# Dispatch of a mixture-of-experts layer: row copies and places issued one tile ahead of their scatter

### What is the reference?

```python
x = x + mamba(layernorm(x))
x = x + cross_attention(layernorm(x), ctx_1024)
xf = layernorm(x).reshape(4096, 256)
shared = silu(xf @ sh_gate_w) * (xf @ sh_up_w) @ sh_down_w
topk_idx, w = route(xf, router_w, e_bias)          # 8 of 64 experts
order = argsort(topk_idx.reshape(-1), stable=True)
sorted_x = xf[order // 8]                          # the dispatch
g, u = ragged_dot(sorted_x, gate_w), ragged_dot(sorted_x, up_w)
o = ragged_dot(silu(g) * u, down_w) * w[order]
out = x + shared + zeros.at[order // 8].add(o)
```

### What does the change do?

The copies and the places of tile `j + 1` are issued at the step at which tile `j` is scattered; at the first such step those of tile 0 are issued ahead of them. GpSimd's program, the three buffers and all waits inside `d_copies` and `d_places` stay as they are.

```diff
@@ ScalarE, the loop over STEPS
                 if chunk_at(i, R_LOGITS) is not None:
                     r_scores(chunk_at(i, R_LOGITS))
-                if sent_at(i) is not None:
-                    d_copies(sent_at(i))
+                if i == SENT[0]:
+                    d_copies(0)
+                if sent_at(i) is not None and sent_at(i) + 1 < TILES:
+                    d_copies(sent_at(i) + 1)
@@ VectorE, extras(i)
                         if part == r_weights and chunk_at(i, offset) == CHUNKS - 1:
                             r_tables()
-                if sent_at(i) is not None:
-                    d_places(sent_at(i))
+                if i == SENT[0]:
+                    d_places(0)
+                if sent_at(i) is not None and sent_at(i) + 1 < TILES:
+                    d_places(sent_at(i) + 1)
```

### What does the profiler show before the change?

The page is one execution under the profiler, slowest core; times in us unless marked ns, Lnnn a source line. Parts: engine busy times, 40 slices in busy tenths (PEclk is TensorE's granted clock), DMA queues, the critical chain, the costliest instruction groups (busy, mean ns, idle before and its releaser), DMA issues.

```text
span 2292.3 us, 40975 instructions
## 1 busy us (share of the span) xinstructions
PE 1914.6 (84%) x9016; PEld 1282.5 (56%) x9017; DVE 1694.3 (74%) x3756; ACT 1179.0 (51%) x2134; POOL 1223.6 (53%) x905
## 2 busy tenths in 40 slices
PE   6993789898998988998989879985999998999700
PEld 2331446555555655666877645554777766777500
DVE  5796999999998999975698866212666655665488
ACT  3676677686776867764666642322333332333200
POOL 0000888786877879751136765664555554555400
PEclk9996899999999999999998879997999998999855
DMA  4244322312132121319942252224676667555487
GB/s 137 118 168 189 106 78 68 97 47 97 43 100 84 57 98 47 97 54 330 339 160 80 93 166 76 95 97 145 184 213 172 193 200 211 172 150 149 166 312 281
DMA packets 167590, 324.91 MB, mean 142 GB/s; under 512 B 21667, under 2 KB 112805, under 8 KB 156453
## 3 DMA queue, kind: packets, MB, share of 16 engines
q1 hardware_dynamic: 88260, 168.14, 22.8%
q10 hardware_dynamic: 51552, 78.65, 11.9%
q0 software_dynamic: 27648, 76.58, 9.1%
HBM read 173.61 MB, written 149.69 MB: 141 GB/s over the span
## 4 chain that ended last, share of the span: by engine, by line
PE 55%; DVE 20%; issue 9%; ACT 6%; DMA 5%; POOL 2%; ACTq 1%; DVEq 1%; SPq 0%; POOLq 0%
PE psum L1304 12%; DVE arena L1485 8%; PE psum L1316 7%; PE psum L1059 6%; PE psum L1026 5%; PE psum L1242 3%; PE psum L1297 3%; DMA arena<-d_outs 3%; PE psum L967 2%; DVE arena L1502 2%; PE psum L970 2%; ACT arena L726 2%; PE psum L1075 2%; PE psum L1310 2%; ACT psum L753 2%
## 5 line engine op out<-in xcount | busy, mean ns | idle before, releaser
L1485 DVE TENSOR_TENSOR_SCAN arena<-psum,arena 128x512 f32<-128x512 f32 x512 | 622.1, 1265 | 39.9 <-ACT psum L753 32.0
L598 POOL TENSOR_TENSOR arena<-arena 128x2048 f32<-128x2048 f32 x128 | 580.5, 4536 | 0.1
L636 POOL DMA_INDIRECT d_outs<-arena x320 | 307.0, 960 | 293.5 <-DVE arena L1818 194.8
L753 ACT ACTIVATE psum<-arena,a_neg 128x512 f32 (+1 forms) x512 | 350.4, 689 | 127.0 <-DVE arena L1485 123.4
L1026 PEld LDWEIGHTS psum<-s_ident,arena 128*128 128x128 f32 x2048 | 244.9, 145 | 304.2 <-ACT arena L726 115.1
L1059 PE MATMUL psum<-arena,s_ident 128*128 128x512 f32 x768 | 407.7, 614 | 0.0
L1026 PE MATMUL psum<-s_ident,arena 128*128 128x128 f32 x2048 | 314.6, 285 | 72.1 <-ACT arena L726 54.7
L1304 PE MATMUL psum<-arena 128*128 x1280 | 336.6, 386 | 13.3 <-DMA arena<-in_experts 11.4
L629 POOL DMA_INDIRECT d_rows<-arena,s_ct x256 | 248.2, 970 | 134.2 <-issue 82.5
L726 ACT ACTIVATE arena<-psum,s_ct 128x512 f32<-128x512 f32 x384 | 259.3, 676 | 53.4 <-PE psum L1026 40.7
L1809 DVE TENSOR_TENSOR arena<-arena,psum 128x128 f32<-128x128 f32 x320 | 92.1, 288 | 205.7 <-ACT arena L900 205.7
(11 more groups left out here) (210 smaller groups left out, 2801.0 us busy)
## 6 DMA issues: line engine op xcount, KB each, us to landing
d_rows<-arena SPq DMA_DIRECT2D x40, 1056.0 KB, 12.3
arena<-d_rows ACTq DMA_DIRECT2D x320, 132.0 KB, 2.3
arena<-d_bc SPq DMA_DIRECT2D x128, 256.0 KB, 3.2
arena<-d_outs ACTq DMA_DIRECT2D x32, 1024.0 KB, 7.2
arena<-in_experts SPq DMA_DIRECT2D x64, 384.0 KB
arena<-d_delta SPq DMA_DIRECT2D x9, 1024.0 KB, 4.8
arena<-d_xc SPq DMA_DIRECT2D x9, 1024.0 KB, 8.0
arena<-d_sz SPq DMA_DIRECT2D x9, 1024.0 KB, 7.1
```

Of the source, the lines that this page charges most:

```text
L598: nc.gpsimd.tensor_tensor(c_dbx[:, n % 2, :].rearrange("p (g t) -> p g t", g=DG), c_u[:, c % 2, :].rearrange("p (g t) -> p g t", g=DG), b, ...
L636: pool.indirect_dma_start(d_outs, bass.IndirectOffsetOnAxis(ap=e_idx[b], axis=0), e_o[b], None).then_inc(e_st[b], 16)
L753: nc.scalar.activation(psum[:, DA + g % DA_BANKS, :], c_delta[:, c % 2, g * CHUNK:(g + 1) * CHUNK], ACT.Exp, scale=a_neg[:, g, n:n + 1]).t ...
L1485: nc.vector.tensor_tensor_scan(c_h[:, n % HSLOTS, g, :], psum[:, DA + g % DA_BANKS, :], c_dbx[:, n % 2, g * CHUNK:(g + 1) * CHUNK], c_carr ...
```

### What were the times without the change?

| quantity | before |
|---|---|
| time, median of 3 | 2288.6 us |
| the profiled execution's own time | 2294.24 us |
| span of its profile | 2292.3 us |
| TensorE busy, share of the span | 84% |
| VectorE, ScalarE, GpSimd busy | 74%, 51%, 53% |
| mean granted TensorE clock | 0.922 of full speed |
| first and last scatter of the dispatch start | 1178.6 us, 1564.0 us |

### What did the forecast say?

The prediction took GpSimd's scatters, 10.1 us a tile, to bound the stage's end; -11.9 us there and +1.9 us for a second copy gave -10, or -8 with a pause: 2279.6 us, between 2275.5 and 2286.5.

### Did it help?

About level: a run takes 0.36% less time than it did.

| | before | after |
|---|---|---|
| time, median of 12 runs each | 2288.5 us | 2279.6 us |
| ratio after / before, 95% interval | | 0.9964 (0.9955 to 0.9972) |
| span of the profile | 2292.3 us | 2277.3 us |
| busy TensorE, VectorE, ScalarE, GpSimd | 84%, 74%, 51%, 53% | 84%, 74%, 52%, 54% |
| mean granted TensorE clock | 0.922 | 0.924 |

The change makes the kernel 0.36% faster: the ratio is worth 8.2 us, between 6.4 and 10.3. The two profiled spans lie 15.0 us apart, more than that. 6.8 us of it were there before anything of the change had run (the first copy starts at 1168.08 us against 1174.92), and such a difference between two executions says nothing of the change. So the stages are compared by stretches that begin and end at the same work in both.

What follows compares the result with a forecast made beforehand.

Steps and rivals of the forecast that it cites:

- the prediction's two sums: Whole kernel: -11.9 + 1.9 = -10 us, or -8 us if a 2.4 us pause in the scatters comes back.
- Four tiles in place of five: End of the dispatch: after ScalarE's copy ending at 1511.8 us, four tiles of scatters remain, not five; 11.9 us off.
- 2.4 us pause: Inside tile 27's scatters: if this odd pause returns in another tile, the end gains about 10 us, not 11.9.
- No new wait for a buffer: Shared stage: copies two tiles apart take 11.5 us a tile against 10.1, so the scatter two tiles back has ended.
- The way to a slower kernel: Attention: waits for scatters two tiles back stop ScalarE and VectorE, 1.26 us at 14 sends, 18 us; slower 0.07.
- The moved places "add nothing": Before 1512 us: waits for VectorE's places and the slot tables go, but this adds nothing to the gain.
- The second copy costs 1.9 us: First sending step: ScalarE makes one more copy of 1.89 us, counted in full as delaying everything behind it.

### Why was the prediction right in time, and which of its steps weren't?

The main cause of the measured outcome: the end of the dispatch is ScalarE's copy of one late tile plus the scatters of the tiles behind it, 10.1 us each. One tile ahead leaves four tiles in place of five, and the last scatter starts 18.8 us after the last gate of the shared expert in place of 31.0. That is 12.2 us, of which attention gives back about 3. The time fell by 8.2 us by the ratio. The forecast, 2279.6 us, stood 9 us under the time before, halfway between the prediction's two sums, 10 us off and 8 us off.

For each kernel, two stretches of its profile, set beside its measured time. "To the last gate" begins at the softmax reduction that follows the step of tile 0, and ends at the shared expert's last gate (us; sums from two decimals):

| written one tile ahead | to the last gate | last gate to last scatter | sum of both, against before | measured by the ratio (95%) |
|---|---|---|---|---|
| nothing (before) | 354.1 | 31.0 | | |
| copies and places | 357.0 | 18.8 | -9.3 | -8.2 (-10.3 to -6.4) |
| copies alone | 353.6 | 24.5 | -7.1 | -6.0 (-8.5 to -3.4) |
| places alone | 353.7 | 31.0 | -0.5 | -0.2 (-2.3 to 1.8) |
| both, up to tile 14 only | 355.6 | 31.0 | +1.4 | +0.2 (-2.3 to 2.5) |
| both, from tile 15 only, one step with two copies | 356.4 | 18.8 | -10.0 | -8.5 (-11.2 to -5.7) |
| the same, tile 15 written at a free step | 353.9 | 18.9 | -12.4 | -13.0 (-16.0 to -10.1) |
| both, tile 0 one step earlier still | 362.2 | 18.9 | -4.1 | -6.2 (-8.7 to -3.7) |

All sums lie in the measured intervals. Each is from one profile of its kernel. How rough that is for the size of a loss in attention, two of them show: the whole change and the kernel that is ahead up to tile 14 only run the same instructions through attention, and took 125.0 and 128.8 us for it.

**Four tiles in place of five.** The prediction put the end of the scatters 11.9 us earlier, by the 0.96 us of a scatter and the 0.30 us between two. It was 12.2. It also left room for the 2.4 us pause inside a tile to come back; it didn't, in any tile.

**No new wait for a buffer.** The writers now wait for the scatter two tiles back. The prediction held that this one would have ended, and in the changed kernel neither ScalarE nor VectorE stood still for a scatter. Before, each had done so once, for 1.6 and 2.3 us. The way to a slower kernel that it named, engines stopped in order by that wait, wasn't taken.

**The moved places "add nothing".** This step failed. The prediction took the waits for places and tables as lying before the chain enters, so that their removal was worth nothing. Removed alone, they are indeed worth nothing (2286.1 us against 2287.4). But with the copies moved alone the kernel gained only 6.0 us, since tile 20's scatters waited 12.75 us, until the slot tables and then the tile's places were done, and GpSimd stayed behind up to the end. 5.7 us of the stage's 12.2 need both parts: with the copies moved alone the last scatter starts 24.5 us after the last gate. The prediction's start times for the whole change were right only because both moved.

**The second copy costs 1.9 us.** This step failed too. The prediction found ScalarE going straight on from the copy to the eviction for attention and put the whole copy on the path. With only the copies ahead, doubled copy included, the next softmax reduction starts 3.9 us after the first copy, exactly as before, and the stretch to the last gate is 353.6 us against 354.1. In the whole change the reduction starts 4.2 us after it, 0.3 more. Slack took the copy up; ScalarE being busy on both sides of an instruction doesn't put it on the critical path. The cost hangs on the step: where a kernel made its two copies at the first step of the shared expert, the gate behind them came 1.8 us later, which is the whole copy.

**In its place: attention slows when scatters run earlier beside it.** This, 2.9 us in the table, is what stood where the 1.9 us was expected. So the sum of -10 came close to the profile's -9.3 by luck in this term: a cost that wasn't there stood for one that the prediction didn't have. The stretch between the first and the last softmax reduction took 121.4 to 122.1 us in all five kernels that leave the scatters of attention at or near their old times (before; copies alone; places alone; both from tile 15 on, in two forms), and 125.0, 128.8 and 130.3 us in the three with copies and places ahead in attention. In none of the eight did an engine wait in attention for one of GpSimd's additions or scatters, so it is not a wait for a semaphore of GpSimd's. Two things are seen in it. The first is on VectorE. Its timeline in the changed kernel, at the moments of the layer norm:

```profile
1259.31 0.39 DVE L1370 TENSOR_TENSOR ln_t<-stat 128x4 f32<-128x4 f32 x1
1259.73 0.62 DVE L1371 TENSOR_TENSOR ln_t<-stat 128x4 f32<-128x4 f32 x1
1260.27 0.15 DVE L1372 TENSOR_TENSOR ln_t<-stat 128x4 f32<-128x4 f32 x1
```

GpSimd's at the same time, with an addition between scatters:

```profile
1259.58 0.74 POOL L621 TENSOR_TENSOR res<-res,arena 128x256 f32<-128x256 f32 x1
1260.48 0.98 POOL L629 DMA_INDIRECT d_rows<-arena,s_ct  x1 [0.17 <-issue]
```

And the same instruction of VectorE before the change (its line was then L1369):

```profile
1266.17 0.17 DVE L1369 TENSOR_TENSOR ln_t<-stat 128x4 f32<-128x4 f32 x1
```

0.62 us in place of 0.17: it ends with GpSimd's addition (1260.35 and 1260.32 us). The Trainium skill, "SBUF — State Buffer", section "SBUF: two separate sides", has VectorE and GpSimd hold one pair of ports in turn, each for a whole instruction, where VectorE's has two SBUF inputs and GpSimd's reads SBUF. This pair of rows agrees.

It went the other way too: at an earlier tile the same instruction took 0.61 us before and 0.17 after. With the stretch's some 400 VectorE instructions matched in order, 14 are over 0.05 us longer than before, 3.2 us in all, and 10 shorter, 1.7 us in all. With the copies moved alone none differs by that much. Of the eleven in the changed kernel that took at least 0.15 us more than their shortest in any kernel, nine overlap an addition of GpSimd's, and two only a scatter. Before there were six, all of them beside an addition. So what slows VectorE is mostly the additions, whose times shift with those of the scatters around them.

The second is TensorE's clock. Some 7 us later, around the next softmax reduction, TensorE waited 3.60 us for ScalarE in the changed kernel and 2.94 at the same place before, and then the granted clock fell. Its timeline before the change:

```profile
1276.37 1.16 PE L1153 MATMUL psum<-arena,s_win 128*128 128x128 f32 x8 [2.94 <-ACT arena L788]
...
1277.58 2.97 PE L1177 MATMUL psum<-arena 128*128 128x34 f32 x16
```

and after it:

```profile
1270.58 1.99 PE L1155 MATMUL psum<-arena,s_win 128*128 128x128 f32 x8 [3.60 <-ACT arena L788]
...
1272.79 3.47 PE L1179 MATMUL psum<-arena 128*128 128x34 f32 x16
```

The attention tile around it, from one softmax reduction to the next (columns: stretch and length; busy us and instructions of TensorE, its weight loads, VectorE, ScalarE, GpSimd; granted clock; share of the DMA engines, GB/s); before, and then after:

```profile
1273.77:1285.49 11.72, 9.12 (x36) 6.92 (x37) 9.16 (x49) 7.23 (x12) 9.30 (x10) 0.71 0.29 104
```

```profile
1267.98:1281.34 13.36, 10.76 (x36) 8.42 (x37) 9.37 (x49) 7.23 (x12) 6.50 (x8) 0.62 0.14 51
```

The granted clock is 0.71 and 0.62 of full speed, a mix of the levels 2.4 and 1.2 GHz, and the tile takes 1.6 us more. In the changed kernel the eight matmuls right behind the wait already ran slow, 1.99 us against 1.16; before, the slow ones began with the 16 after them. The Trainium skill, "TensorE: Matmul & The Clock Gate", section "HAM oscillation — how this bites in real kernels", describes a TensorE that waits, falls to the lower clock and starts its next work slow; the changed kernel's rows agree with that.

In the five kernels with short attention three of the thirteen tiles have a granted clock under 1, and they are the same three. The three kernels with long attention have more such tiles, or lower clocks in them. In the kernel that is ahead up to tile 14 only, a tile took 8.69 us at 0.80; before, the same tile took 7.49 at full clock. Before, and then that kernel:

```profile
1255.88:1263.37 7.49, 6.68 (x43) 5.27 (x43) 7.15 (x28) 5.83 (x10) 5.66 (x7) 1.00 0.26 91
```

```profile
1251.98:1260.67 8.69, 7.49 (x39) 5.34 (x37) 7.23 (x28) 5.68 (x9) 6.56 (x8) 0.80 0.26 94
```

Tiles whose clock is at least 0.05 lower than before hold 1.6 of the 2.8 us in the whole change, 5.4 of 6.6 in the kernel that is ahead up to tile 14, and 5.6 of 8.2 in the one with tile 0 a step earlier still. So most of the loss lies where the clock fell.

That attention slows when both writers are ahead there is shown by the three kernels that have it and the five that don't. What makes the clock fall in those tiles stays open, as does how much of the loss the longer VectorE instructions cause, by themselves or by making TensorE wait: the two were only seen together, and no kernel took either away. Such a tile also comes by chance: ahead of the first copy, where nothing of any change has run, one tile of the kernel before took 8.5 us at 0.80, and 7.4 us in the profiles of the seven others.

### What carries over to other kernels?

Where a chain ends in one engine working off a queue, find the last item at which that engine still waited; the end is that moment plus the items behind it, and moving the producers one item ahead takes off one item, here 10.1 us, and with it the 2.1 us of a pause. Move all producers of an item together: copies alone gave half, places alone nothing. Move them only in the stage that sets the end, and in steps that have room, since a second copy cost nothing at one step and 1.8 us at another: kept out of attention, with no step doubled, the same move was worth 13.0 us in place of 8.2.

### What did the runs show of the hardware?

Putting scatters earlier, with no engine waiting for them in attention and with the same work, made the attention beside them 3 to 8 us longer per 122. A 128x4 tensor-tensor operation on VectorE took 0.62 us in place of 0.17 while GpSimd added a 128x256 tile, and with 0.66 us more of idle time on TensorE the tile around it had a granted clock of 0.62 in place of 0.71. An instruction stream that was the same through attention took 125.0 us for it in one profile and 128.8 in another. The first copy of the dispatch started 6.8 us apart in the profiles before and after, with nothing changed ahead of it, so spans of single profiles can't be set against each other whole.
